# Layer 1 of a two-layer triangular depthwise convolution: the order of its steps, and when its chunks are split

**Profiler page.** How to read it: one execution, slowest core, us unless ns; L and a number is a source line. 1 busy time by engine, 2 the same in 40 slices (tenths; PEclk the granted TensorE clock), 3 DMA queues, 4 the chain that set the end, 5 groups by cost and what they waited for, 6 DMA issues and landing times.

```text
span 413.4 us, 6257 instructions; the slowest of 8 cores (406.9 to 413.4 us)
## 1 busy us (share of the span) xinstructions
PE 382.6 (93%) x2332; PEld 247.6 (60%) x2332; DVE 282.7 (68%) x612; ACT 210.1 (51%) x268; POOL 66.2 (16%) x182
## 2 busy tenths in 40 slices
PE   4999999999946999999996998999999988899994
PEld 1895758777623655565553554555566655675683
DVE  2176787637697999989875438244999987863443
ACT  2341945976812577887565751214546634432222
POOL 1220411102000036211311002121000100010123
PEclk8788999999995999999999899999999998999998
DMA  8999999999745992643796000469999997333332
GB/s 215 304 332 309 328 327 338 335 329 329 257 142 122 227 177 73 202 113 107 209 205 223 0 2 1 157 142 203 205 203 194 204 224 243 135 122 147 140 136 96
DMA packets 15806, 80.16 MB, mean 194 GB/s; under 512 B 1952, under 2 KB 4384, under 8 KB 15008
## 3 DMA queue, kind: packets, MB, share of 16 engines
q1 hardware_dynamic: 15776, 79.77, 68.2%
HBM read 61.94 MB, written 34.59 MB: 234 GB/s over the span
## 4 chain that ended last, share of the span: by engine, by line
PE 51%; DMA 20%; DVE 17%; issue 5%; ACT 4%; POOL 1%; SPq 1%; POOLq 0%; DVEq 0%; ACTq 0%
PE psum L1130 33%; PE psum L1266 13%; DMA big<-xu 8%; DMA big<-xs 5%; DMA out_l<-big 5%; DVE store L1101 3%; PE psum L1317 2%; PE psum L1192 2%; DVE bn L856 2%; DMA store<-xl 1%; PE psum L1287 1%; DVE big L1103 1%; DVE big L996 1%; ACT junk L705 1%; DVE big L1087 1%
## 5 line engine op out<-in xcount | busy, mean ns | idle before, releaser
L1130 PE MATMUL psum<-store,wparts 128*128 128x376 f16 (+21 forms) x804 | 132.2, 323 | 3.2 <-DVE store L1016 3.2
L1130 PE MATMUL psum<-store,bands 128*128 128x384 f32 (+23 forms) x384 | 119.2, 460 | 4.7 <-POOL store L625 4.7
L1130 PEld LDWEIGHTS psum<-store,wparts 128*128 128x128 f16 x804 | 76.9, 97 | 55.6 <-issue 5.5
L1130 PEld LDWEIGHTS psum<-store,bands 128*128 128x128 f32 x384 | 72.8, 203 | 38.6 <-issue 14.6
L1266 PE MATMUL psum<-store,wparts 128*128 128x336 f16 (+26 forms) x618 | 62.6, 254 | 6.7 <-DVE big L1094 4.7
L1266 PEld LDWEIGHTS psum<-store,wparts 128*128 128x128 f16 x618 | 42.7, 97 | 22.0 <-issue 7.6
L856 DVE BATCH_NORM_STATS2 bn<-store 128x6 f32<-128x512 f32 (+4 forms) x88 | 43.4, 562 | 17.1 <-POOL store L625 17.1
L798 ACT ACTIVATE big<-psum,sc 128x352 f32<-128x352 f32 (+14 forms) x25 | 18.1, 726 | 62.3 <-PE psum L1266 30.9
L856 DVE BATCH_NORM_STATS2 bn<-big 128x6 f32<-128x512 f32 (+1 forms) x48 | 29.5, 679 | 24.5 <-DMA big<-xu 24.5
L718 ACT ACTIVATE store<-store,sc 128x128 f32<-128x128 f32 (+15 forms) x32 | 36.9, 1193 | 10.9 <-DMA store<-xl 10.9
L697 ACT ACTIVATE store<-psum 128x128 f32<-128x128 f32 (+10 forms) x22 | 17.6, 804 | 40.0 <-PE psum L1130 33.6
(11 more groups left out here) (212 smaller groups left out, 406.4 us busy)
## 6 DMA issues: line engine op xcount, KB each, us to landing
big<-xu SPq DMA_DIRECT2D x16, 1023.5 KB, 22.7
out_u<-xu SPq DMA_DIRECT2D x16, 1023.5 KB, 16.5
store<-xl SPq DMA_DIRECT2D x2, 1032.0 KB, 12.2
store<-xl SPq DMA_DIRECT2D x2, 968.0 KB, 25.8
store<-xl SPq DMA_DIRECT2D x2, 904.0 KB, 26.1
out_l<-big SPq DMA_DIRECT2D x2, 896.0 KB, 11.3
store<-xl SPq DMA_DIRECT2D x2, 840.0 KB, 28.7
store<-xl SPq DMA_DIRECT2D x2, 776.0 KB, 28.9
```

What stands on the lines that cost most here:

```text
L1130: ins = T.matmul(out[:, t:t + cnt, o:o + width], wt, src[:, :, p0:p0 + width], start=b not in seen, stop=last_of[b] == n)
```

**Old kernel.**

| | us |
|---|---|
| device time, median of 3 | 417.38 (416.4 to 418.64) |
| device time of the profiled execution | 415.23 |
| its span, slowest core (6) | 413.4 |
| TensorE busy | 382.6 (93%) |
| VectorE busy | 282.7 (68%) |
| ScalarE busy | 210.1 (51%) |

**Task.**

```python
def _L1_conv_ref(x, weight):      # L0 is the same with its own weight: 6 x 11 taps, one filter for each of 16 channels
    causal_mask = jnp.tril(jnp.ones((H, W), dtype=bool))          # H = W = 2048
    xm = jnp.where(causal_mask, x, jnp.zeros((), x.dtype))
    y = jax.lax.conv_general_dilated(xm, weight[:, None, :, :], window_strides=(1, 1),
        padding=((5, R - 1 - 5), (5, S - 1 - 5)), dimension_numbers=('NCHW', 'OIHW', 'NCHW'), feature_group_count=C)
    return jnp.where(causal_mask, y, jnp.zeros((), y.dtype))
x = x + _L0_conv_ref(_gn(x), L0_conv_weight)                      # _gn: group norm over pairs of channels
x = x + _L1_conv_ref(_gn(x), L1_conv_weight)
```

**Patch.** Before, all ten plain steps come first: (0,0) (0,1) (1,0) (1,1) (0,2) (1,2) (0,3) (1,3) (0,4) (1,4), then the paired steps. After, step 6 on is (0,5) (0,3) (1,5) (1,3) (0,6) (0,4) (1,6) (1,4), then (0,7) and so on as before. Before, two splits stand behind each of steps 3 to 13. After, the numbers behind steps 1 to 14 are 1, 0, 2, 2, 2, 1, 2, 1, 2, 1, 2, 2, 2, 2. The last hunk only indexes PSUM by unit where steps and units no longer count alike.

```diff
-STEPS1 = [(ch, q) for pair in ((0, 1), (2,), (3,), (4,)) for ch in range(CPG) for q in pair] + [(ch, q) for q in range(FE, NQ) for ch in range(CPG)]
-SPLITS = STEPS1[CPG * FE:]
+SPLITS = [(ch, q) for q in range(FE, NQ) for ch in range(CPG)]
+STEPS1 = [(ch, q) for pair in ((0, 1), (2,)) for ch in range(CPG) for q in pair]
+for _n, _late in enumerate([(ch, q) for q in (3, 4) for ch in range(CPG)]):
+    STEPS1 += [SPLITS[_n], _late]
+STEPS1 += [cq for cq in SPLITS if cq not in STEPS1]
...
-SPLIT_SLOT0 = 3
+SPLITS_UPTO = [0, 1, 1, 3, 5, 7, 8, 10, 11, 13, 14, 16, 18, 20, 22]
...
 def splits_after(s):
 
-    return range(min(NE, max(0, 2 * (s - SPLIT_SLOT0))), min(NE, max(0, 2 * (s - SPLIT_SLOT0) + 2)))
+    upto = [0] + SPLITS_UPTO
+    return range(upto[min(s, len(upto) - 1)], upto[min(s + 1, len(upto) - 1)])
...
                     if STEPS1[s][1] < FE:
-                        run(ps1(s), plan1(s, (1, 0))).then_inc(s_mm1, 1)
+                        run(ps1(u[1]), plan1(s, (1, 0))).then_inc(s_mm1, 1)
```

**Predicted.** TensorE bounds layer 1, its work unchanged: 11 us of new idle time, about 1 us of lowered clock, less 6 us taken away, given as about 5 us slower, 422 us; 8 times in 10 between 416 and 426.

**Effect.** New time over old: 1.0359, so slower.

The changed kernel takes 432.73 us (median of 4 runs, 431.98 to 463.67; the longest of them is a disturbed run and is not in the ratio), the kernel before, beside it, 417.46 us. The ratio is 1.0359, 95% interval 1.0322 to 1.0396: about 15 us slower. The profiled span grew from 413.4 to 430.1 us, on core 6 both times, so that the same core can be compared with itself.

The account below looks back on a forecast made before the run.

Parts of the forecast that it names:

- the two units of (0,5) send (0,3) to a bank just used: PSUM: units of (0,5) get banks 0-2 and 3-5, (0,3) gets banks 0-3 and waits for the unit just finished.
- VectorE comes to them near 311 us: Reading out (0,5): VectorE, busy with earlier work, comes to its units near 311 us and is through both near 313.
- The gap was put at about 5 us: Ahead of (0,3): TensorE ends (0,5) near 308 us and idles about 5 us.
- a bare reading out: Reading a paired unit out of PSUM takes about 2 us even when nobody is busy.
- the conflict at bank 3: (0,3) gets banks 0-3 while the second unit of (0,5) holds 3-5; same at (0,4) behind (0,6).
- The gaps ahead of (1,3), (0,4) and (1,4): New TensorE idle time ahead of these plain steps, estimated at 1.5, 3 and 1.5 us.
- About 1 us of lowered clock: TensorE behind the longest new gap: lowered clock adds about 1 us.
- About 6 us that come back: Where paired steps begin: old gaps of 3.27 and 1.57 us and slow matmuls, about 6 us, can come back.
- the spreading of the splits: VectorE's splits, spread and started earlier, serve to bring back the about 6 us where the paired steps begin.
- The stores change little: Stores, whole kernel: the change was to alter them little; no size given.

**Why the prediction was right about the mechanism and wrong about the size.**

**The main cause of the measured 15 us.** The change puts paired steps, whose units take three banks of PSUM, between plain steps, which take four of the eight. A plain step must then wait until VectorE has read out one of the two paired units ahead of it, and in VectorE's program other work stands ahead of that reading out: the "splits", which prepare the chunks of later paired steps. On core 6, the slowest before and after, TensorE idles 5.08, 2.77, 3.52 and 2.05 us ahead of the four plain steps (0,3), (1,3), (0,4) and (1,4) (channel, chunk), 13.42 us in all. The first three of these gaps are also followed by a stretch at half clock, which costs 7.3 us more; about 6.4 us of older gaps and slow matmuls are gone in return. The runs bear this out: the new order alone, with the old schedule of splits, took 1.0424 times the kernel before (the whole change 1.0359); the new schedule alone took 1.0037 times. With no split ahead of the reading out of those paired units the first gap fell from 5.08 to 2.14 us, the second and fourth vanished, and the third fell from 3.52 to 2.04 us on five of the eight cores; on the other three a late output store held it.

**That the two units of (0,5) send (0,3) to a bank just used, and that VectorE comes to them near 311 us: right.** It came at 311.01 and was through at 313.3. The gap was put at about 5 us and is 5.08 us. The 2 us that a bare reading out was to cost is right too: 2.04 to 2.14 us were left where no split stood ahead. The prediction laid weight on the conflict at bank 3 as well. With the second unit moved off that bank, the gaps ahead of (0,3) and (0,4) shrank by only 1.1 us each: the queue of work ahead of the reading out is the larger part.

**The gaps ahead of (1,3), (0,4) and (1,4), put at 1.5, 3 and 1.5 us: a little small.** They are 2.77, 3.52 and 2.05 us, 2.3 us more in sum. At the first of them VectorE waits 0.93 us for ScalarE's high parts before it can begin its splits, a wait that the prediction does not name. A gap of 0.91 us ahead of (1,7) wasn't foreseen.

**About 1 us of lowered clock, behind the longest gap alone: this is the step that failed.** The four plain steps take 11.31, 10.09, 10.50 and 7.78 us, 39.68 us together. At full clock the same four take 8.42, 8.42, 7.79 and 7.78 us, 32.41 us, as single ones of them did in this kernel and in the runs with shorter gaps. So the lower clock cost 7.3 us on the slowest core, and 4.2 to 7.3 us over all eight. The prediction took its price from the first three matmuls behind one gap of the kernel before, 1.04 us where they took 0.61 us at full clock, and counted it behind one gap where three were followed by it. Even in the kernel before the stretch is longer than those three matmuls: twelve are slow, 1.6 us longer in sum. Six of them at full clock and the same six behind the gap, and the window (columns as above) in which the clock stands at 0.50:

```profile
334.58 0.95 PE L1266 MATMUL psum<-store,wparts 128*128 128x352 f16 x6
...
344.23 1.66 PE L1266 MATMUL psum<-store,wparts 128*128 128x352 f16 x6
```
```profile
343.00:345.00 2.00, 2.00 (x8) 1.06 (x7) 2.00 (x6) 0.68 (x2) 0.64 (x2) 0.50 0.46 137
```

In the changed kernel the clock stands at 0.50 for over 5 us behind the 5.08 us gap. The Trainium skill says in "TensorE: Matmul & The Clock Gate", section "What's actually happening", that the clock has two states only, half and full rate; the trace agrees, with stretches at 0.50 and at 1.00, and values between only where a stretch spans both.

**About 6 us that come back: of the right size, by another way.** The two old gaps of 3.27 and 1.57 us and the slow matmuls behind the first, 6.4 us, are indeed gone in the changed kernel. But it is not the spreading of the splits that brings them back. In the old order the new schedule left 3.76 us on the slowest core, where ScalarE waited 3.44 us for an output store; where no store was late it cut the first gap by 0.4 us, from 2.29 to 1.87 us, but the gaps behind it grew by more, 5.24 us together against 3.86 us. With the new order and the old schedule the old gaps were gone: long plain steps now stand between the paired ones, and beside (0,3) VectorE works off its splits and still idles 6.97 us. Of the 3.27 us, 2.3 us are VectorE's work, as on every core, and 1 us is a late store on core 6 alone; it went when the copies of the upper triangle were moved away.

**"The stores change little": true of the changed kernel only.** ScalarE waits 1.9 us for stores in it, against 5.2 us before, on core 6. Once the splits were out of the way, a store became the longest wait of all on three of the eight cores: on core 6 ScalarE waited 7.58 us and TensorE idled 6.92 us.

**The sum on core 6.** The forecast's own sum, 11 us of gaps and 1 us of clock less 6 us, makes 6 us and not the 5 us that it goes on with. Measured, between the start of layer 1's second part and the first matmul of (0,7), the kernel before takes 106.2 us (254.55 to 360.77) and the changed one 121.25 us (255.07 to 376.32). Of the 15.0 us, 13.64 us are new gaps (0.22 us ahead of the second unit of (0,5) among them) and 7.3 us the lower clock behind them, less 6.4 us for the old gaps and their slow matmuls; that makes 14.5 us. The last 0.5 us is in how idle time is counted: a matmul's record lasts 0.29 us though the next one starts 0.13 us behind it, so that each gap costs 0.16 us more than its idle time, and there are five gaps where two were. The rest of the 16.7 us in the span is 0.5 us ahead of this stretch and 1.2 us behind it, most of that the gap ahead of (1,7). Set against the forecast's terms, the clock is 6.3 us short, the gaps are 2.6 us short, and its addition 1 us.

**What to carry to other kernels.**

An engine that works in program order reads a buffer out when it comes to it, not when the buffer is full: when steps are interleaved, ask of every step whose buffer it takes over, and what stands ahead of that reading out in the reader's program. A step that needs four of eight banks, behind two units that take three each, always waits for one of them, so mixing them turns slack of the reader into idle time of TensorE. Price each idle gap together with the stretch of lower clock that may follow it, read over the whole stretch and not from its first matmuls, and allow for it at every gap, as far down as about 2 us here. Compare a core with itself: a wait that holds the slowest core can be absent on most others. And before counting on time that comes back, look for the second wait that ends just before the first.

**What the runs showed of the hardware.**

- The clock's answer to the same gap differs from core to core, though the gaps agree within 0.02 us. In the changed kernel the plain step behind the 3.52 us gap took 10.50 us on core 6 and 7.79 us on core 5; the one behind the 2.05 us gap took 7.78 us on core 6 and 9.44 us on core 5. Two rows of core 5 show it:

```profile
348.50 7.79 PE L1134 MATMUL psum<-store,wparts 128*128 128x384 f16 x54 [3.52 <-DVE big L1098]
363.14 9.44 PE L1134 MATMUL psum<-store,wparts 128*128 128x384 f16 x54 [2.06 <-DVE edges L1098]
```

  The shorter gap was followed by the lower clock and the longer one was not. In the run with no split ahead of the paired units, a gap of 2.13 or 2.14 us ahead of (0,3) was followed by it on four cores (10.08 us instead of 8.42) and not on the four others. Over the four plain steps, core 2 lost 4.2 us and core 6 lost 7.3 us to it, which is a part of the difference of their spans (420.6 and 430.1 us); core 2 was also 6.1 us earlier when (0,3) began.
- The same store takes very different times to land by what shares the queue with it and how close: on core 6 the output of (0,3), with copies of 1 MB within DRAM around it, took 9.6 us in the changed kernel and 20.5 us in the run with no split ahead of the paired units. Moving eight such copies from the plain steps to the paired ones turned 5.2 us of ScalarE's waits for these stores into 41.4 us on core 6, and the kernel took 4.5% longer.
